# Retention step: another order of TensorE's work, one decay frame for the sequence, state sums on GpSimd

**Trace summary.** How to read it: one execution, slowest core, us unless ns; L and a number is a source line. 1 busy time by engine, 2 the same in 40 slices (tenths; PEclk the granted TensorE clock), 3 DMA queues, 4 the chain that set the end, 5 groups by cost and what they waited for, 6 DMA issues and landing times. The chain is left out here.

```text
span 588.1 us, 14041 instructions
## 1 busy us (share of the span) xinstructions
PE 528.0 (90%) x4404; PEld 414.8 (71%) x4404; DVE 493.4 (84%) x1816; ACT 362.9 (62%) x831; POOL 214.6 (36%) x224
## 2 busy tenths in 40 slices
PE   0788899999999999999989997996499999897994
PEld 0656788878888888888877564994255777456992
DVE  6799999999999999999887787788958999993663
ACT  2577887887887887887767494686143310122860
POOL 2343543534534534534540073573200000072761
PEclk9999999999999999999999899899699999998998
DMA  8969999993000000000000311323000000012315
GB/s 307 366 191 181 183 184 178 187 179 58 2 2 2 2 3 2 2 2 3 2 1 2 116 47 56 94 62 99 0 0 1 2 1 1 1 51 60 100 56 161
DMA packets 61129, 43.29 MB, mean 74 GB/s; under 512 B 4640, under 2 KB 58272, under 8 KB 60800
## 3 DMA queue, kind: packets, MB, share of 16 engines
q1 hardware_dynamic: 56160, 35.42, 30.0%
q0 software_dynamic: 2496, 5.13, 2.6%
q10 hardware_dynamic: 2400, 1.84, 1.0%
HBM read 18.38 MB, written 24.01 MB: 72 GB/s over the span
## 5 line engine op out<-in xcount | busy, mean ns | idle before, releaser
L550 POOL TENSOR_TENSOR qk<-cosq,sinq 128x512 f32<-128x512 f32 x32 | 44.0, 1376 | 166.1 <-DVE cosq L870 166.1
L530 POOL TENSOR_TENSOR att<-att,small 128x512 f32<-128x512 f32 x64 | 80.3, 1275 | 6.7 <-ACT att L360 6.7
L1234 POOL DMA_INDIRECT rows_back<-ffn_yt,ffn_front x46 | 47.1, 1024 | 41.2 <-DVE ffn_yt L1585 39.9
L368 ACT ACTIVATE xz<-resid,nmr,rs 128x128 f32<-128x128 f32 x128 | 53.0, 481 | 13.0 <-DVE nmr L932 12.9
L1414 PE MATMUL banks<-ffn_xtT,ffn_wt 128*128 128x128 f32 x368 | 51.4, 285 | 2.0 <-DVE ffn_hr L1579 1.9
L1414 PEld LDWEIGHTS banks<-ffn_xtT,ffn_wt 128*128 128x128 f32 x368 | 47.0, 200 | 2.9 <-ACT ffn_wt L1261 2.1
L820 DVE TENSOR_TENSOR att<-banks,small 128x512 f32<-128x512 f32 x64 | 43.9, 686 | 2.2 <-PE banks L589 1.0
L1086 PE MATMUL banks<-small 128*128 128x512 f32 (+1 forms) x74 | 31.7, 547 | 13.1 <-POOL osc_taps L1657 11.5
L1225 POOL DMA_INDIRECT rows_in<-ffn_front,ffn_slot x32 | 31.7, 989 | 29.7 <-DVE ffn_slot L1497 20.8
L1217 POOL MEMSET ffn_all_one<- 128x8 f32 x2 | 0.2, 105 | 106.2 <-POOLq L1649 83.8
L360 ACT ACTIVATE att<-banks 128x512 f32<-128x512 f32 x64 | 38.3, 603 | 0.2 <-PE banks L589 0.2
(11 more groups left out here) (260 smaller groups left out, 1446.9 us busy)
## 6 DMA issues: line engine op xcount, KB each, us to landing
rows_in<-zero_rows SPq DMA_DIRECT2D x16, 1032.0 KB, 18.9
shared_tab<-in_rot SPq DMA_DIRECT2D x3, 1024.0 KB, 12.7
routed_sb<-in_routed SPq DMA_DIRECT2D x1, 3072.0 KB, 11.9
ffn_front<-rows_in SPq DMA_DIRECT2D x46, 64.5 KB, 1.8
ffn_yg<-rows_back SPq DMA_DIRECT2D x8, 256.0 KB, 4.0
shared_tab<-in_rot ACTq DMA_DIRECT2D x1, 1024.0 KB, 10.0
w<-in_W SPq DMA_DIRECT2D x2, 512.0 KB, 7.3
times<-in_times SPq DMA_DIRECT2D x1, 1024.0 KB, 5.1
```

The source lines that it names most:

```text
L368: ins = act.activation(xz[:, n], resid[:, (g % GROUPS) * 2 + n % 2], ACT.Identity, scale=rs[:, n:n + 1], bias=nmr[:, n:n + 1])
L530: pool.tensor_tensor(att[:, c, HALF:HEADS], att[:, c, HALF:HEADS], spread(causal.unsqueeze(1), 1, HALF), ALU.mult) \
L550: pool.tensor_tensor(qk[:, v].rearrange("p a b c -> p (a b c)"), cosq[:].rearrange("p a b -> p (a b)"), sinq[:].rearrange("p a b -> p (a b ...
L1234: pool.indirect_dma_start(rows_back, bass.IndirectOffsetOnAxis(ap=token, axis=0), yt[:, j % RING], None).then_inc(stored[j % RING], 16)
```

**Old kernel.**

| | before |
|---|---|
| median of 3 runs | 591.1 us (587.41 to 593.54) |
| span of the profiled execution | 588.1 us |
| PE busy | 528.0 us, 90% |
| DVE busy | 493.4 us, 84% |
| ACT busy | 362.9 us, 62% |
| POOL busy | 214.6 us, 36% |
| 150 to 250 us of it: PE / DVE / ACT / POOL busy | 100.0 / 93.7 / 82.7 / 44.8 us |
| granted TensorE clock, 20 to 300 us | 1.00 |

**Task.**

```python
def _decay_matrix(S):
    gammas = 1.0 - jnp.exp(jnp.linspace(np.log(1 / 32), np.log(1 / 64), H))
    diff = n[:, None] - n[None, :]
    return jnp.where(diff >= 0, gammas ** diff, 0.0)          # one (S, S) matrix per head

def _retention(x, Wq, Wk, Wv, Wg, Wo, gn_s, gn_b, Dm, cos, sin):
    Q, K, V = heads(x @ Wq), heads(x @ Wk), heads(x @ Wv)
    Q, K = _rotate(Q, cos, sin), _rotate(K, cos, -sin)
    att = jnp.einsum('bnhd,bmhd->bhnm', Q, K) * Dm
    Y = jnp.einsum('bhnm,bmhd->bnhd', att, V)
    Y = (Y - mean(Y)) * rsqrt(var(Y) + EPS)                   # per head
    return swish(x @ Wg) * (Y * gn_s + gn_b) @ Wo

for i in range(4):
    Yr = _retention(_layer_norm(X), ...) + X
    X = gelu(_layer_norm(Yr) @ W1[i]) @ W2[i] + Yr
```

**Patch.** The positions' decays in the rotation tables are counted from the middle of the whole sequence and no longer from the start of each chunk, so the state is a plain sum and the decays per chunk go. DVE takes both chunks' products out of PSUM in one instruction; the two additions to the state move to POOL, on a ring of four states and no longer two. PE's step now begins with MLP up and queries and keys, and ends with outputs and scores: MLP up, queries and keys, values and gate count as the next step's (their lags rise by one), so that the round of work is outputs, scores, MLP up, queries and keys, outputs turned, values and gate, projection, MLP down. ACT and DVE get new orders within a step, and the tail steps (not shown) likewise.

```diff
     cos, sin = np.cos(ang), np.sin(ang)
-    i = np.arange(T) % P
+    i = np.arange(T) - T // 2
     up = gam[None, :] ** i[:, None]
...
     causal = (np.arange(P)[:, None] <= np.arange(P)[None, :]).astype(np.float32)
-    dec = np.repeat((gam[head] ** P)[:, None], NCH, 1)
-    dec[:, NCH - 1] = 0.0
     eye = np.eye(P, dtype=np.float32)
-    small = np.concatenate([eye, causal, block, hm, dec, routing_tables()], 1).astype(np.float32)
+    small = np.concatenate([eye, causal, block, hm, routing_tables()], 1).astype(np.float32)
     return rot, np.ascontiguousarray(small)
...
         att = sb("att", [P, 2, HEADS, P])
-        state = sb("state", [P, 2, D])
+        state = sb("state", [P, STATES, D])
         kvm = sb("kvm", [P, 2, D])
...
                 def mlp_hidden(t, u, on):
-                    if on(6):
-                        g = t - 6
+                    if on(7):
+                        g = t - 7
                         wait(act, s["w2_ready"], g)
...
                 def step(t, u, on):
-                    if t < STEPS:
-                        tables_doubled(t, u, on)
+                    if t < STEPS + 2:
+                        first_raw(t, u, on)
+                        second_raw(t, u, on)
+                        mlp_hidden(t, u, on)
                         mlp_rows(t, u, on)
...
                         values_copied(t, u, on)
-                        first_raw(t, u, on)
                         outputs_kept(t, u, on)
-                        second_raw(t, u, on)
                         heads_scaled(t, u, on)
...
                         qk_copied(t, u, on)
+                        queries_by_head(t, u, on)
                         rows_copied(t, u, on)
                         outputs_copied(t, u, on)
-                        mlp_hidden(t, u, on)
-                        queries_by_head(t, u, on)
                     else:
                         tables_doubled(t, u, on)
+                        mlp_hidden(t, u, on)
                         mlp_rows(t, u, on)
-                        values_copied(t, u, on)
-                        first_raw(t, u, on)
-                        second_raw(t, u, on)
                         outputs_kept(t, u, on)
...
                         heads_scaled(t, u, on)
-                        qk_copied(t, u, on)
                         rows_copied(t, u, on)
-                        queries_by_head(t, u, on)
                         outputs_copied(t, u, on)
-                        mlp_hidden(t, u, on)
...
                         .then_inc(s["att_masked_rest"], 1)
+
+                def first_state(t, u, on):
+                    if on(2):
+                        g = t - 2
+                        wait(pool, s["kv_taken"], g + 1)
+                        wait(pool, s["state_ready"], 2 * g)
+                        wait(pool, s["state_read"], 2 * g - 2)
+                        pool.tensor_tensor(state[:, (2 * g + 1) % STATES], state[:, 2 * g % STATES], kvm[:, 0],
+                                           ALU.add).then_inc(s["state_ready"], 1)
+
+                def second_state(t, u, on):
+                    if on(2) and t - 2 < STEPS - 1:
+                        g = t - 2
+                        after = state[:, (2 * g + 2) % STATES]
+                        wait(pool, s["state_ready"], 2 * g + 1)
+                        wait(pool, s["state_read"], 2 * g - 1)
+                        if (g + 1) % GROUPS:
+                            pool.tensor_tensor(after, state[:, (2 * g + 1) % STATES], kvm[:, 1], ALU.add) \
+                                .then_inc(s["state_ready"], 1)
+                        else:
+                            pool.memset(after, 0.0).then_inc(s["state_ready"], 1)
...
                     constants(t, u, on)
+                    first_state(t, u, on)
+                    first_masked(t, u, on)
                     rotated(t, u, on)
-                    first_masked(t, u, on)
+                    second_state(t, u, on)
                     second_masked(t, u, on)
...
                     wait(pe, s["qexp_act"], g + 1)
-                    wait(pe, s["att_raw"], 2 * g)
-                    wait(pe, s["att_masked"], 2 * g)
                     for c in range(2):
...
                     for c in range(2):
-                        pe.matmul(b_y[:, c * P:c * P + P], state[:, c], qkT[:, v, 0, c], start=(c == 0), stop=False,
+                        pe.matmul(b_y[:, c * P:c * P + P], state[:, (2 * g + c) % STATES], qkT[:, v, 0, c], start=(c == 0), stop=False,
                                   skip_group_check=True).then_inc(s["state_read"], 1)
...
                         if on(2):
-                            wait(pe, s["kv_taken"], 2 * (t - 1))
+                            wait(pe, s["kv_taken"], t - 1)
                         wait(pe, s["gy_ready"], g + 1)
...
                 def mlp_up(t, u, on):
-                    if on(6):
-                        g = t - 6
+                    if on(7):
+                        g = t - 7
                         fill(t)
-                        wait(pe, s["xzT_sb"], t + 1)
+                        wait(pe, s["xzT_sb"], t)
                         for f in range(2):
...
                 def queries_keys(t, u, on):
-                    if on(0):
-                        if not on(6):
-                            wait(pe, s["xzT_sb"], t + 1)
-                        wait(pe, s["qkT_sb"], t)
+                    if on(1):
+                        g = t - 1
+                        if not on(7):
+                            wait(pe, s["xzT_sb"], t)
+                        wait(pe, s["qkT_sb"], g)
                         for c in range(2):
                             ins = pe.matmul(b_wq[:, 256 * c:256 * c + 256], xzT[:, c],
-                                            wqkvg[:, layer(t), 0:2, :], start=True, stop=True)
+                                            wqkvg[:, layer(g), 0:2, :], start=True, stop=True)
                         ins.then_inc(s["qk_ready"], 1)
...
                 def values_gate(t, u, on):
-                    if on(0):
-                        if on(6):
-                            wait(pe, s["hT_sb"], t - 5)
-                        wait(pe, s["v_centred"], 2 + 2 * (t // GROUPS))
+                    if on(1):
+                        g = t - 1
+                        if on(7):
+                            wait(pe, s["hT_sb"], t - 6)
+                        wait(pe, s["v_centred"], 2 + 2 * (g // GROUPS))
                         for c in range(2):
-                            pe.matmul(b_xv[:, c * P:c * P + P], xzT[:, c], wqkvg[:, layer(t), 2, :],
+                            pe.matmul(b_xv[:, c * P:c * P + P], xzT[:, c], wqkvg[:, layer(g), 2, :],
                                       start=True, stop=True)
-                        pe.matmul(b_xv[:, 256:512], wqkvg[:, layer(t), 3, :], xzT[:, 0:2],
+                        pe.matmul(b_xv[:, 256:512], wqkvg[:, layer(g), 3, :], xzT[:, 0:2],
                                   start=True, stop=True).then_inc(s["vg_ready"], 1)
...
                         pe.wait_ge(s["loaded_w"], 16 * N_W)
-                    if t < STEPS + 1:
-                        outputs_turned(t, u, on)
-                        project(t, u, on)
-                        mlp_down(t, u, on)
-                        heads_turned(t, u, on)
-                        rows_turned(t, u, on)
-                        qk_turned(t, u, on)
-                        keys_by_values(t, u, on)
-                        both_outputs(t, u, on)
-                        mlp_up(t, u, on)
-                        queries_keys(t, u, on)
-                        values_gate(t, u, on)
-                        both_scores(t, u, on)
-                    else:
-                        outputs_turned(t, u, on)
-                        project(t, u, on)
-                        mlp_down(t, u, on)
-                        heads_turned(t, u, on)
-                        rows_turned(t, u, on)
-                        mlp_up(t, u, on)
-                        both_outputs(t, u, on)
+                    mlp_up(t, u, on)
+                    queries_keys(t, u, on)
+                    outputs_turned(t, u, on)
+                    values_gate(t, u, on)
+                    project(t, u, on)
+                    mlp_down(t, u, on)
+                    heads_turned(t, u, on)
+                    rows_turned(t, u, on)
+                    qk_turned(t, u, on)
+                    keys_by_values(t, u, on)
+                    both_outputs(t, u, on)
+                    both_scores(t, u, on)
...
-                def chunk_decay(g, c):
-                    return decay[:, bass.ds((g & (GROUPS - 1)) * 2 + c, 1)]
-
-                def keys_values(g, c):
-                    wait(dve, s["state_ready"], 2 * g + c - 1)
-                    wait(dve, s["kv_ready"], g + 1)
-                    dve.scalar_tensor_tensor(out=kvm[:, c], in0=b_og[:, c * P:c * P + P],
```

(59 more changed lines are left out.)

**Outcome.** Change in run time: +6.9%.

The kernel takes 630.83 us (median of 6 runs, 628.54 to 633.96) against 591.95 before (587.41 to 593.54): recorded ratio 1.0691, 95% interval 1.0661 to 1.0721. The kernel is slower by about 39 us. The profiled execution's span is 629.2 us against 588.1.

A forecast was written before the change was run, and what follows sets the result against it. The prediction took PE to bound the steady retention: 21 us saved from its load waits, about a quarter given back, 15 to 16 us net off 591.95, tail and feed-forward unchanged, so 576 us, 564 to 591 at 8 in 10.

The forecast's parts named there:

- DVE has room: DVE in each step: loses two state updates and two products, gains one wider product; nearly 1 us less work.
- two of TensorE's waits: PE's weight loads for scores and values and gate stop waiting: 13.3 us of 180, 21 us over some 32 steps.
- PE is the limit of the steady retention: Steady retention: PE busy for the whole of 150 to 200 us, a step near 8.8 us.
- POOL's sums: Two additions moved to POOL, about 0.35 us each; they fit, since POOL waits 98.9 us of 180.
- The order gives back about a quarter: Rotation, POOL's sum and gate, with little slack in one step, return about a quarter of the saving: 15 to 16 us net.
- the slower way: The loop of rotation, POOL and gate becomes PE's new wait, 0.7 us or more a step: some 600 us; slower 0.13.

**Why the prediction was wrong.**

The prediction was 576 us, from 564 to 591, faster; the kernel took 630.83 (591.95 before). Two of its steps failed: that DVE has room, because it loses work, and that two of TensorE's waits are worth 21 us.

**The main cause.** Operations of VectorE (DVE) with two inputs in SBUF stood still while an operation of GpSimd (POOL) that reads SBUF ran, and the change moved POOL's operations onto them. A product of 128x22 numbers in DVE's chain of small operations (its reciprocal square root) took 1,140 ns (its twin 182) and ended 0.05 us after POOL's score mask; the gate product took 693 ns (423 before), beside POOL's state sum. With only the start of POOL's first mask moved behind DVE's scaling of the heads, the product took 182 ns, the steady step fell from 9.76 to 8.80 us, and the kernel from 630.83 to 599.58. In the profiled executions that is all of the steady loss (221.0 us for the last 25 of the 31 steps between the cosines, against 221.9 before and 244.9 in the changed kernel) and 9.2 us of the 18.0 lost in the first six.

The Trainium skill ("SBUF — State Buffer", section "Who interferes with whom") states that a DVE instruction with two SBUF inputs contends with a GpSimd instruction that reads SBUF; its section "SBUF: two separate sides" states that whichever of the two starts first gets the shared ports for its whole length. This trace agrees: the two DVE operations began 0.20 and 0.04 us behind POOL's and finished 0.05 and 0.28 us after it. DVE's score masks, which read one of their inputs from PSUM, kept their time: 682 ns on average (686 before), the second of a step beside POOL's state sum and mask.

**The second cause** is the place of DVE's first score mask inside the chain of small operations. In the first steps, where the pipeline is not yet full, DVE waits there for the scores (8.2 us in the first six) and TensorE (PE) later waits for the gate (up to 3.47 us). With POOL's first mask and first state sum already moved, taking DVE's mask out of the chain brought the first six steps from 60.3 to 53.7 us and the kernel from 598.26 to 590.28. Part of this is TensorE's clock: over those steps the granted clock was 0.94 on average, and 0.97 with the mask out as well (0.85 in the changed kernel, 1.00 before; means of times at 1.2 and 2.4 GHz). PE was idle for 14.8 and then for 10.8 us of them, so by an estimate from its busy time some 4 of the 6.6 us are waits and most of the rest is longer matmuls (the 16 score matmuls of a step took 2.09 us in one of the first steps of the changed kernel and 1.15 at a granted clock of 1.00). Of the 18.0 us lost by the change in these steps, its idle time explains 8.0 (17.6 us against 9.6) by the same estimate. What causes the last 3.6 us by which the first six steps exceed those of before was not tested.

The two causes overlap. With POOL left as the change had it, taking DVE's mask out of the chain alone brought the kernel from 630.83 to 606.58 us and the steady step from 9.76 to 9.23, though POOL's mask still held an operation of the chain (1,090 ns in place of 182). With POOL's operations out of the way the same edit was worth only 0.05 us in a steady step (8.76 to 8.71). So in the steady steps the mask's place costs little unless POOL also holds the chain.

Point by point:

- *PE is the limit of the steady retention before the change, at a step near 8.8 us.* Right: 8.83 us by the starts of the cosine (the 40 masks in 180 us from which it was read would give 9.0). With both causes taken away PE was busy for 50.00 of 50 us again.
- *Two waits of PE's weight loads, 13.3 us in 180, go, which is worth 21 us in all.* The term was mis-sized. With both causes taken away, the load of the values no longer waited and that of the scores waited 4.2 us of 180 (7.0 before), but the last 25 steps took 218.6 us against 221.9: 3.3 us less. The 13.3 us were idle time of the weight loads. The matmul rows of before showed PE itself idle for only 0.2 us in the same 180: most of a load's wait passed while earlier matmuls still ran. About 0.13 us a step came back, not 0.65, and no run separates what of it is PE's new order and what DVE's lighter work.
- *DVE loses nearly 1 us of work a step and so has room.* This is the step that failed where the kernel lost its time. The counts were right (the joint product took 391 ns, for 0.4 estimated), the conclusion was not. Durations were added as if they stayed the same in any order. Blocked time counts as busy: DVE lost 96 instructions and showed 18 us more busy time in the whole kernel.
- *POOL's sums are about 0.35 us each and fit.* They took 0.46 us and did fit: with both causes taken away and the sums still on POOL, PE was full. What mattered was not POOL's total, but what DVE was doing when POOL ran. Before, POOL worked mostly beside DVE's operations out of PSUM; with the mask ahead of the rotation's sum it worked beside the chain.
- *The order gives back about a quarter, 5 to 6 us; the slower way: the loop of rotation, POOL's sum and gate becomes PE's new wait, 0.7 us or more a step, some 600 us.* PE did wait there: 0.96 us a step for the cosine. But the loop was not too long by itself: with POOL's mask moved PE's wait fell to 0.2 us in 180, with the same order on PE. So the place of the wait was foreseen and its reason was not. The sum for the slower way also mixed two lengths: it set the 13 us saved in 180 against the loss over all 32 steps; with the 21 us of its own saving and 0.7 us a step it comes out near 592. And the first steps were not in the sum at all; they hold 18.0 us of the loss.

**What to carry to other kernels.**

Before moving work between DVE and GpSimd, or moving it in time, list DVE's operations with two SBUF inputs and see which of them GpSimd's work will now run beside: here a product of 22 elements per partition waited for most of a 1.3 us operation, on the path that set the step. Compare the idle time of the weight loads with what the matmul rows show as idle: here 0.65 us a step of the first brought 0.13. And a wait put into the middle of a dependent chain can cost while a pipeline fills, even if the steady steps hide it: here, with the lower clock that came with it, 6.6 us in the first six steps, and 0.05 in a steady one.

**What the runs showed of the hardware.**

- DVE operations of three sizes and kinds with two SBUF inputs were held alike: a plain product of 22 elements per partition (1,140 ns, 182 alone), a fused link of the chain (1,090 ns, once it had moved under POOL's mask; 182 otherwise) and a product of 256 (693 ns, 423 alone) all ended after POOL's operation.
- An operation with one SBUF input was held too: in the first steps the chain's operation of a tensor with a constant (`tensor_scalar`, 128x22) began 0.03 us behind POOL's state sum and took 0.45 us, against 0.17 us in steady steps, where nothing of POOL's runs beside it. The Trainium skill ("SBUF — State Buffer", section "Who interferes with whom") names `tensor_scalar` among the operations that can take the shared ports when their operands allow it.
- POOL is held the other way round, by less: before the change its rotation sum began 0.16 us behind DVE's scaling of the heads, which has two SBUF inputs, and took 1,388 ns on average; after it, out of the way, 1,275. In the first steps of the kernel before, where no heads are scaled yet, the same sum took 1,260 to 1,270 ns. Groups before and then after, 100 to 280 us:

```profile
L550 POOL TENSOR_TENSOR qk<-cosq,sinq 128x512 f32<-128x512 f32 x20 | 27.8, 1388 | 98.9 <-DVE cosq L870 98.9
```

```profile
L563 POOL TENSOR_TENSOR qk<-cosq,sinq 128x512 f32<-128x512 f32 x18 | 22.9, 1275 | 42.4 <-DVE cosq L866 42.4
```
